# Four layers of attention on one core: sums spread by DMA, small matmuls at full width, and a new order of the steps

## The edit

Five things change. (1) In layers 0 and 2 the sums of each half of the queries are taken by themselves, four rows of 128; VectorE inverts them straight out of the bank, and four transfers of SyncE's queue copy each row to all 128 partitions, over the buffer of the sums. The gather, the high and low parts and the spreading matmul go. (2) In layer 3 and in the turns and the spread of layer 1, matmuls of 16, 17 or 32 rows or columns get 65 or 128, filled with zeros or neighbours that a scale of zero removes. (3) Layer 1's maxima are taken by half of the queries, and their shift row is turned and sent in four rounds instead of two. (4) The three square-root steps and the norm of layer 3 on GpSimd, and the scales on VectorE, get places of their own in the order. (5) The table of times is new, with a period of 177.157 instead of 205.571; the first four and the last three images have tables of their own.

```diff
+WIDE = HALF_C + 1
-PERIOD = 205.571
+PERIOD = 177.157
...
-        def begin(i):
...
+        def times(i):
+            if i < len(EARLY):
+                return EARLY[i]
+            return LATE[i - images] if images - i <= len(LATE) else TIME
+        def template(i):
+            return [(i * PERIOD + t, name, args) for name, axes in STEPS.items()
+                    for t, args in zip(times(i)[name], product(*axes))]
...
+        def max_place(k):
+            g, h, a, t, kh = k // (4 * T), k // (2 * T) % 2, k // T % 2, k // 2 % (T // 2), k % 2
+            return 2 * g + a, T // 2 * h + t, kh
...
-            def m_row(b, g):
...
+            def m_row(b, r):
+                sp.wait_ge(sem.chain, chain_left("m_neg", b, r))
+                for a in range(2):
+                    row = 32 * (r % 2) + T * a
+                    sp.dma_start(f32(qs[SHIFT_ROW::HEAD_ROWS, 2 * (r // 2) + a, half(r % 2)]),
+                                 f32(neg[row:row + T, r // 2, :])).then_inc(sem.m_row[r], 16)
...
-            def f_gather(b, layer):
...
+            def f_return(b, h, layer):
+                f = full(layer)
+                sp.wait_ge(sem.chain, chain_left("f_recip", b, h, layer))
+                for j in range(4):
+                    part = slice(h * HALF + j * C, h * HALF + (j + 1) * C)
+                    row = f_rz[32 * j:32 * j + 1, h, :].rearrange("a (x n) -> a x n", x=1)
+                    sp.dma_start(fsum[:, part], row.broadcast_to([1, C, C])).then_inc(f.row[h], 16)
...
-                if u == 1 and layer == 0:
-                    after(pool, (sem.f2.z, b.shift(-3), PER.f_z, 1),
-                          (sem.f0.z, b.shift(-1), PER.f_z, 1))
...
+                if kt == 1 and layer == 0:
+                    after(pool, (sem.f2.div, b.shift(-3), PER.f_div, h + 1),
+                          (sem.f0.div, b.shift(-1), PER.f_div, h + 1))
...
+            def f_recip(b, h, layer):
+                dve.wait_ge(f.z, b.at(PER.f_z, h + 1))
...
+                dve.reciprocal(f_rz[:, h, :], P_CHAIN[0:97, 0:C]).then_inc(sem.chain, 1)
...
             def f_divide(b, h, layer):
                 f, q = full(layer), half(h)
+                dve.wait_ge(f.row[h], b.at(PER.f_row, PER.f_row))
                 dve.wait_ge(f.num, b.at(PER.f_num, h + 1))
-                dve.wait_ge(f.rb, b.at(PER.f_rb, h + 1))
-                dve.tensor_tensor(f_num[:, q], f_num[:, q], P_CHAIN[:, :], ALU.mult)\
-                   .then_inc(sem.chain, 1)
+                dve.tensor_tensor(f_num[:, q], f_num[:, q], fsum[:, q], ALU.mult)\
+                   .then_inc(f.div, 1)
...
+            def m_turn(b, r):
+                pe.wait_ge(sem.m_both, b.at(PER.m_both, r + 1))
+                chain_free("m_neg", b, r)
+                mm(P_CHAIN[0:WIDE, 0:C], mx1[:, r % 2, :], mat("ident")).then_inc(sem.m_t, 1)
...
             def s_scores(b, r, u):
-                if u == 0 and r % 2 == 0:
-                    pe.wait_ge(sem.m_row, b.at(PER.m_row, 16 * (r // 2 + 1)))
+                if u == 0:
+                    pe.wait_ge(sem.m_row[r], b.at(PER.m_row, PER.m_row))
...
-                mm(P_CHAIN[:, :], spread_r[:, :], zrow[0:SPREAD, half(h)]).then_inc(sem.o_rb, 1)
+                mm(P_CHAIN[:, :], spread_r[:, :], zrow[:, half(h)]).then_inc(sem.o_rb, 1)
...
-            def f_sums(b, layer):
+            def f_sums(b, h, layer):
+                pe.wait_ge(f.sum, b.at(PER.f_sum, (T - 1) * (h + 1)))
...
                 for j in range(4):
-                    part = slice(j * N // 4, (j + 1) * N // 4)
-                    last = mm(P_CHAIN[32 * j:32 * j + 1, 0:N // 4], ones[:, 0:1], fsum[:, part])
+                    part = slice(h * HALF + j * C, h * HALF + (j + 1) * C)
+                    last = mm(P_CHAIN[32 * j:32 * j + 1, 0:C], f32(ones_r[:, 0:1]), fsum[:, part])
...
-            def f_spread(b, h, layer):
...
-                mm(P_CHAIN[:, :], ones_r[r, :], zrow[r, half(h)]).then_inc(f.rb, 1)
...
-                    last = mm(P_CHAIN[0:D3 + 1, 0:C + 1], ka[:, t, :], tm[:, t, 2 * D3:W3 + 1],
+                    wide = slice((D3 + 1) * t, (D3 + 1) * t + WIDE)
+                    last = mm(P_CHAIN[0:WIDE, 0:C + 1], ka_flat[:, wide], tm[:, t, 2 * D3:W3 + 1],
...
-                    last = mm(P_CHAIN[0:D3 + 1, tile(t)], t_dn[:, 4 * h + t, :], mat("ident"))
+                    wide = slice((D3 + 1) * (4 * h + t), (D3 + 1) * (4 * h + t) + WIDE)
+                    last = mm(P_CHAIN[0:WIDE, tile(t)], t_dn_flat[:, wide], mat("ident"))
```

More of the change, by code:

```diff
@@ L66 @@
[L66 to L73, removed]
@@ L174 @@
-    t_scale=[849.817],
-    t_turn=[862.257, 863.812],
-    t_turned=[850.439, 857.281],
-    t_out=[868.788, 872.209],
-    t_leave=[857.903, 865.989],
-    store=[910.151])
+    load=[0.01],
+    g_stat=[3.812],
+    g_average=[14.796],
+    g_var=[15.192],
+    g_apply=[18.225],
+    f_qk=[49.261, 528.502, 52.267, 531.391, 55.73, 533.891, 64.92, 538.671],
+    f_hi=[50.442, 529.766, 53.825, 532.572, 56.911, 535.071, 66.516, 539.852],
+    f_lo=[51.847, 531.171, 55.24, 533.977, 58.316, 536.476, 67.93, 541.257],
@@ new lines @@
+    f_value=[68.1, 541.482, 70.774, 543.843],
+    f_keep=[69.633, 542.702, 72.073, 545.062],
+    f_vlo=[70.86, 543.929, 73.339, 546.29],
+    f_max=[68.989, 542.371, 71.742, 544.732, 79.58, 546.802, 81.92, 548.867, 85.986, 551.053,
+        90.172, 553.439, 95.071, 557.465, 97.345, 559.851],
+    f_max_read=[69.783, 543.165, 72.536, 545.526, 80.644, 547.591, 82.709, 549.656, 86.901, 552.163,
+        91.087, 554.285, 96.069, 558.574, 98.134, 560.64],
+    f_shift=[84.205, 551.154, 100.005, 563.025],
@@ new lines @@
+    f_base=[90.637, 553.138, 120.642, 564.659],
+    f_based=[92.221, 553.695, 123.441, 565.91],
+    f_scores=[85.289, 542.716, 93.725, 556.233, 100.807, 558.125, 109.449, 562.615, 111.84, 564.766,
+        114.019, 568.898, 120.07, 572.467, 125.17, 579.025, 128.738, 581.264, 133.869, 587.732,
+        140.565, 594.344, 145.63, 596.955, 149.508, 601.499, 152.319, 604.252, 156.863, 610.227,
+        159.12, 612.459],
+    f_less=[92.993, 555.419, 95.479, 557.254, 101.828, 561.774, 110.499, 563.636, 112.89, 567.744,
+        116.94, 570.045, 124.031, 573.903, 126.317, 580.172, 130.174, 584.182, 139.464, 589.323,
+        143.322, 596.223, 146.881, 598.265, 151.449, 603.149, 153.661, 608.872, 158.121,
+        611.522, 161.843, 615.311],
@@ new lines @@
+    f_exp=[94.335, 556.133, 96.307, 558.104, 102.542, 562.488, 112.097, 564.459, 114.531, 569.41,
+        119.478, 574.471, 125.639, 579.537, 127.915, 584.246, 130.888, 590.715, 140.718,
+        593.619, 144.036, 596.936, 147.595, 602.09, 152.825, 604.764, 157.142, 610.738, 159.631,
+        612.971, 164.364, 617.268],
+    f_plo=[95.62, 557.418, 98.769, 561.789, 105.004, 565.255, 114.559, 567.728, 119.893, 571.872,
+        122.366, 576.933, 128.101, 581.999, 130.574, 587.945, 132.173, 592, 143.18, 596.081,
+        146.498, 600.636, 150.057, 607.286, 155.287, 608.522, 159.604, 613.2, 162.093, 616.666,
+        166.826, 619.73],
@@ new lines @@
+    f_add=[0.01, 0.01, 97.531, 559.329, 103.767, 564.018, 113.321, 566.491, 115.795, 570.635,
+        121.129, 575.696, 126.864, 580.762, 129.337, 585.471, 0.01, 0.01, 141.943, 594.844,
+        145.261, 598.161, 148.82, 603.57, 154.05, 606.049, 158.367, 611.963, 160.856, 614.436,
+        165.589, 618.493],
+    f_pv=[97.685, 558.822, 101.379, 563.187, 113.447, 568.326, 118.394, 573.383, 122.041, 578.453,
+        124.598, 583.163, 129.654, 589.631, 134.441, 592.103, 138.098, 594.916, 146.202,
+        600.801, 150.08, 603.555, 156.058, 609.654, 158.548, 611.882, 162.96, 616.185, 168.458,
+        620.344, 173.471, 621.068],
@@ new lines @@
+    f_move=[135.59, 593.127, 174.962, 622.092],
+    f_sums=[136.145, 605.956, 166.928, 624.762],
+    f_recip=[138.704, 606.976, 167.835, 626.187],
+    f_return=[139.604, 607.876, 168.735, 627.087],
+    f_divide=[172.771, 613.43, 175.646, 630.919],
+    p_stat=[178.162],
+    p_average=[182.529],
+    p_var=[183.776],
+    p_apply=[191.739],
+    p_qk=[193.033, 196.207, 202.493, 220.654],
+    p_hi=[194.214, 197.448, 204.839, 222.131],
+    p_lo=[195.619, 198.852, 206.254, 223.857],
+    p_value=[235.891, 238.363],
@@ new lines @@
+    p_keep=[237.45, 240.354],
+    stack=[229.044, 319.16],
+    m_max=[261.201, 265.36, 269.779, 277.291, 279.567, 281.4, 283.284, 285.255, 287.54, 289.931,
[6 rows of a table added]
+    m_max_read=[261.756, 265.916, 270.739, 277.846, 280.122, 281.956, 283.957, 285.935, 288.245,
[6 rows of a table added]
+    m_both=[305.321, 341.493, 394.737, 433.872],
+    m_turn=[306.466, 346.186, 395.883, 434.508],
+    m_neg=[307.145, 346.887, 396.562, 436.09],
+    m_row=[307.47, 348.291, 396.886, 436.414],
+    s_scores=[318.74, 320.573, 324.497, 328.375, 330.809, 335.139, 337.415, 341.45, 343.643, 346.744,
[6 rows of a table added]
@@ new lines @@
+    s_exp=[319.422, 322.239, 325.798, 329.057, 332.529, 335.821, 339.134, 342.567, 345.351,
```

(210 more changed lines are left out.)

839 lines of the change are left out of this document (704 added, 135 removed), and 188 rows, old and new, of tables (m_max, m_max_read, s_exp, s_scores).

## The program it belongs to

```python
# layer 0: group norm, one head of width 128 over 1024 tokens, projection, residual
attn = softmax(einsum('bnd,bmd->bnm', q, k) * C ** -0.5)
out  = einsum('bnm,bmd->bnd', attn, v) @ Wp.T + bp;  x = out + xn
# layer 1: group norm, 8 heads of width 16, projection, residual
attn = softmax(einsum('bhqd,bhkd->bhqk', q, k))
x = (attn @ v) @ wp.T + bp + x
# layer 2: instance norm, one head of width 128, residual
attn = softmax(einsum('bcq,bck->bqk', q, k) * C ** -0.5)
x = x + einsum('bck,bqk->bcq', v, attn)
# layer 3: linear attention with l2-normed Q, K of width 16
tailor_sum = 1.0 / (N + einsum('bnc,bc->bn', Qn, Kn.sum(-1) + EPS))
matrix_sum = value_sum[:, :, None] + einsum('bnm,bmc->bcn', Qn, einsum('bmn,bcn->bmc', Kn, V))
x = gamma * matrix_sum * tailor_sum[:, None, :]
```

## Baseline

| what | value |
|---|---|
| time, median of 3 runs | 6110.75 us (6108.04 to 6114.91) |
| span of the profiled execution | 6119.0 us |
| TensorE busy | 5733.8 us (94%), 28818 matmul records |
| VectorE busy | 4583.2 us (75%) |
| ScalarE busy | 4154.7 us (68%) |
| GpSimd busy | 3432.1 us (56%) |
| chain that ended last | TensorE 76%, VectorE 15%, ScalarE 3%, issue 2% |
| DMA engines' mean busy share, 1000 to 2000 us | 0.12 |

### Its profile

One profiled execution on the slowest core, in us unless ns is written; L12 is line 12 of the kernel. 1 busy time (PEld: TensorE's weight loads), 2 busy tenths in 40 slices (PEclk: granted clock), 3 DMA queues, 4 the chain that ended last, 5 costly groups with the idle time before them and its releaser, 6 DMA issues.

```text
span 6119.0 us, 81671 instructions
## 1 busy us (share of the span) xinstructions
PE 5733.8 (94%) x28818; PEld 2703.8 (44%) x28818; DVE 4583.2 (75%) x5748; ACT 4154.7 (68%) x5764; POOL 3432.1 (56%) x2739
## 2 busy tenths in 40 slices
PE   5789999999999999999999999999999999999885
PEld 2334444444444444444444444444444444444332
DVE  2677777877877778777777787777778777778642
ACT  2367777777777776777777777777777777777652
POOL 4336565556665655665555666555566655556333
PEclk7799999999999999999999999999999999999986
DMA  1011111011101101110101110110111011111100
GB/s 34 7 27 24 25 25 26 21 31 28 31 19 30 27 21 31 28 28 23 26 21 31 28 31 19 31 26 21 31 28 30 20 26 24 28 31 28 23 10 8
DMA packets 103479, 154.22 MB, mean 25 GB/s; under 512 B 63776, under 2 KB 66080, under 8 KB 102944
## 3 DMA queue, kind: packets, MB, share of 16 engines
q1 hardware_dynamic: 103072, 149.00, 10.9%
HBM read 18.13 MB, written 16.78 MB: 6 GB/s over the span
## 4 chain that ended last, share of the span: by engine, by line
PE 76%; DVE 15%; ACT 3%; issue 2%; POOL 1%; DMA 1%; SPq 1%; POOLq 0%; DVEq 0%; ACTq 0%
PE p_chain L1257 17%; PE p_max L1257 16%; PE p_sc L1257 12%; PE p_full L1257 11%; PE p_acc L1257 11%; PE p_head L1257 9%; DVE mx_half L1064 8%; DVE f2mx L1059 3%; ACT p L928 2%; DVE fp L1113 1%; DVE f0mx L1059 1%; ACT exact L835 0%; DVE x L1163 0%; POOL fsum L779 0%; DVE f_num L1131 0%
## 5 line engine op out<-in xcount | busy, mean ns | idle before, releaser
L1064 DVE TENSOR_REDUCE mx_half<-p_max 128x2 f32<-128x1024 f32 x2048 | 2508.6, 1225 | 882.7 <-PE p_max L1257 868.6
L928 ACT ACTIVATE p<-p_head 128x1024 f32<-128x1024 f32 x2048 | 2093.7, 1022 | 1001.0 <-PE p_head L1257 915.0
L758 POOL TENSOR_TENSOR fp_lo<-fp,fp_hi 128x512 fp32r<-128x512 f32 x1024 | 1319.8, 1290 | 866.7 <-ACT fp L892 866.5
L779 POOL TENSOR_TENSOR fsum<-fsum,fp 128x512 f32<-128x512 f32 x768 | 988.2, 1287 | 270.2 <-ACT fp L892 270.0
L1257 PE MATMUL p_acc<-p,v 128*17 128x512 f32 x8192 | 1080.0, 602 | 7.1 <-ACT p L928 7.0
L1257 PE MATMUL p_max<-ks,qs 63*128 63x512 f32 x4096 | 972.0, 471 | 79.5 <-DVE mx_half L1064 57.4
L1257 PE MATMUL p_head<-qs,ks 64*128 64x512 f32 x4096 | 966.0, 467 | 30.4 <-ACT p L928 17.9
L890 ACT ACTIVATE fp_hi<-fp 128x512 fp32r<-128x512 f32 x1024 | 642.8, 628 | 371.9 <-DVE fp L1113 293.6
L1257 PEld LDWEIGHTS p_max<-ks,qs 63*128 63x128 f32 x4096 | 386.8, 186 | 776.1 <-DVE mx_half L1064 614.4
L1257 PEld LDWEIGHTS p_head<-qs,ks 64*128 64x128 f32 x4096 | 385.9, 185 | 749.4 <-issue 412.2
L892 ACT ACTIVATE fp<-fp 128x512 f32<-128x512 f32 x1024 | 632.8, 618 | 0.0
(11 more groups left out here) (189 smaller groups left out, 8135.5 us busy)
## 6 DMA issues: line engine op xcount, KB each, us to landing
qs<-cq_hi SPq DMA_DIRECT2D x128, 256.0 KB, 4.7
ks<-ck_hi SPq DMA_DIRECT2D x128, 256.0 KB, 4.7
x_in<-x_dram SPq DMA_DIRECT2D x32, 512.0 KB, 3.4
qs<-cq_lo SPq DMA_DIRECT2D x64, 256.0 KB, 4.4
ks<-ck_lo SPq DMA_DIRECT2D x64, 256.0 KB, 5.1
out_dram<-x SPq DMA_DIRECT2D x32, 512.0 KB, 2.9
o<-o SPq DMA_DIRECT2D x256, 32.0 KB, 2.0
zrow<-rz SPq DMA_DIRECT2D x128, 16.0 KB
```

The source lines that it names most:

```text
L758: pool.tensor_tensor(fp_lo[u % 2][:, :], fp[u % 2][:, :], f32(fp_hi[u % 2][:, :]), ALU.subtract).then_inc(f.plo, 1)
L779: pool.tensor_tensor(dst, dst, fp[u % 2][:, :], ALU.add).then_inc(f.sum, 1)
L928: act.activation(p1[slot][:, 2 * pr:2 * pr + 2, :], P_HEAD[:, :].rearrange("p (e n) -> p e n", e=2), ACT.Exp, scale=float(DH) ** -0.5).the ...
L1064: dve.reduce_max(mx_half[:, pr, :, t, kh], P_MAX[:, :].rearrange("p (e n) -> p e n", e=2), AX.X)\
```

## On the chip

Change in run time: +11.6%.

| | before | after |
|---|---|---|
| time, median | 6112.8 us (6108.04 to 6114.91, 4 runs) | 6822.7 us (6815.29 to 6827.93, 4 runs) |
| ratio after / before | | 1.116, 95% interval 1.1144 to 1.1175 |
| span of the profiled execution | 6119.0 us | 6825.8 us |
| matmul records | 28818 | 29330 |

The change made the kernel 11.6% slower; forecast were 5920 us.

The account below looks back on a forecast made before the run. TensorE's work and order, busy 97% mid-run, were taken to set the time. From 6111 us, minus 115 us (3.7 per image over 31 periods), 30 us idle and about 45 us at the ends gives 5920 us, between 5840 and 6040.

Parts of the forecast that it names:

- the sum: TensorE's work per image: four places of the change add up to minus 3.7 us, 115 us over 31 periods.
- the way to the other side: Four spread transfers in SyncE's queue, sums' buffer taken until the division: 12 us per image added, about 6300 us; slower 0.08.
- The spreading matmul goes away: Layers 0 and 2: the matmul spreading the reciprocals goes, 64.2 us busy and 35.1 idle over the run, 3.1 per image.
- Sums plus 0.6: Sums take twice the instructions at half the columns; their 39.2 us may grow by half, plus 0.6 us per image.
- turn plus 0.8 us: The turn of the shifts runs four times instead of twice at 0.4 us each, plus 0.8 us per image.
- twelve shape changes at 0.17 us fewer: Full-shape layer-3 steps, turns and spreads save about twelve array-shape changes, estimated 0.17 us each, minus 2 us per image.
- Of the 5 us idle per image one goes: Mid-run on TensorE, the new order removes one of 5 us idle per image, 30 us in all.
- The ends recover 45 us: Filling and emptying the pipeline: own times for the end images should recover about 45 us.

## Looking back

### Why the prediction was wrong

The forecast was 5920 us, between 5840 and 6040; measured were 6822.7 us against 6112.8 before. Everything in the sum was work or idle time that TensorE itself gains or loses, and the cost that decided was priced only in the way to the other side.

**The main cause.** The reciprocals of layers 0 and 2 go to all partitions by four DMA transfers per half where one matmul did it before, and VectorE's division waits for them at an early place in its fixed order. From the first issue to the division it is 10.4 to 11.1 us, of which the four issues take 4.0 us; the kernel's order table leaves 5.6, 3.8 and 6.9 us in three of the four places per image (33 us in the fourth, which hardly ever waits), and VectorE waits for the rest: 4.9, 6.8 and 3.4 us. Over the run it stands 515.8 us in front of the divisions, and the maxima behind them, which free TensorE's banks, stand with it. With all transfers kept but the division not waiting, the kernel took 6298.5 us, 524 us less. With the divisions moved later in VectorE's order and the whole computation kept it took 6529.3 us, which brought the wait down to 206.1 us.

**The second part.** Without the transfers the kernel took 6037.6 us, another 261 us less than with the transfers and no wait. They fill SyncE's one queue: behind four of them the next issues take 1.9 to 2.8 us in place of 0.6, and the transfer that gathers layer 1's row sums, in the same queue, comes late; VectorE's wait for it is 205.1 us with the transfers and 14.8 us without. In the stretch read, the gather was issued 6.6 us later than the order table has it, against a wait of 6.3 us, so issue time alone can make the wait. Issuing the gather ahead of the six transfers that stack the next image's queries and keys gained nothing (6827.5 us): its wait fell to 10.4 us, but the next transfer of the same chain, the row of the inverted sums, was then issued 6.7 us late and held TensorE up 163.6 us over the run. Whether slower landing has a share in the 261 us stays open; another issuing engine was not tried. With one of each four transfers the kernel took 6038.8 us (a single run), as without any, so the cost lies in there being four, with their issues and bytes.

**Point by point.**

- *The spreading matmul goes away: minus 3.1 us per image.* Right that it goes, wrong that it goes for nothing. In its place stand waits of VectorE of 16.1 us per image for the spreads and 6.4 us for the gather. TensorE's idle time rose from 5.3 to 25.2 us per image, and its busy time by 5.3 us. This is the step that failed: the sum booked what left TensorE and put the wait for the transfers that replace it at zero.
- *If every spread holds TensorE up by 3 us, with four per image, about 6300 us.* This way to the other side named the place rightly, four transfers in SyncE's one queue, and the size too small: the transfers cost 24.8 us per image (205.9 against 181.1 without them). What it held to be blocked, the buffer of the sums, was not: GpSimd, which fills it, shows no wait for a division before a write there. Blocked was VectorE, which stands at the division and leaves TensorE's banks full, and the rest of SyncE's queue. Its sum is short as well: 12 us more and 3.1 not saved, over 31 periods on top of 5920, are about 6390 and not 6300. The chance of slower, 0.08, was far too low: the order table gives the planned distance from transfer to division, 3.8 to 6.9 us in three places, and it was not set against the time that four issues and a landing take.
- *Sums plus 0.6, turn plus 0.8 us, twelve shape changes at 0.17 us fewer: minus 3.7 us per image with the matmul.* Of the minus 3.7, 1.1 us was idle time before the spreading matmul; the terms of work come to −2.6 us, and without the transfers TensorE is busy 172.8 us per image against 175.4, −2.6 us. That the two agree is in part luck: the sums came out smaller than booked, and the shape changes weren't isolated. In the kernel after, the groups read (1024 records of sums of 128 columns, 256 of turns with 65 columns of weights):

```profile
L2054 PE MATMUL p_chain<-fsum,ones_r 128*1 128x128 f32 x1024 | 51.6, 273 | 0.3 <-POOL fsum L1581 0.3
...
L2054 PE MATMUL p_chain<-cw,mx 128*65 128x128 f32 x256 | 51.3, 282 | 0.2 <-DVE mx L1867 0.2
```

  The sums grew from 39.2 to 51.6 us, 0.4 us per image, and the turns from 25.4 to 51.3 us, 0.8 us per image. With the spreading matmul's 2.0 us that leaves −1.8 us for the shapes and the new order together; no run has the one without the other. In one row of the timeline the turn follows a full-array matmul 0.23 us later, where the 32-column turn of before came 0.50 us later:

```profile
3040.03 0.39 PE L2054 MATMUL p_sc<-f0q_hi,f0k_lo 128*128 128x512 f32 x1
3040.26 0.38 PE L2054 MATMUL p_chain<-cw,mx 128*65 128x128 f32 x2
3040.39 0.48 PE L2054 MATMUL p_full<-fp_hi,f0v_hi 128*128 128x512 f32 x1
```

- *Of the 5 us idle per image one goes.* Wrong even without the transfers: idle was 8.3 us per image there, so the period came out at 181.1 us against 180.7 before. TensorE's waits from 1000 to 5000 us in the run without the transfers:

```profile
PE p_max L2044 <- DVE mx_half L1850: 57.1, 111, 1.0
PE p_max L2044 <- DVE f0mx L1845: 30.9, 66, 1.1
PE p_sc L2044 <- DVE fp L1904: 22.0, 23, 1.0
```

  Before, the wait for mx_half had 20.6 us in this stretch and the one for f0mx 4.2. VectorE is busy 149.8 us per image there, 143.2 before, and the prediction left this work out: the reciprocals straight out of the bank alone take 121.4 us over the run, where the small ones of before with their high and low parts took 35.1. So TensorE waits for VectorE. This is read from two traces; no run tells VectorE's added work from the new order.
- *The ends recover 45 us.* Too small: the ends (the span less 31 periods, good to some 15 us) fell from 519 to 422 us without the transfers, 97 us, and to 444 us with them. So the whole gain of the rest of the change, 79 us, comes from the ends and none from the middle.

### What to carry to other kernels

When a value goes from one engine to another by a transfer in place of a matmul, write down for every consumer the time from the producer's end to the consumer's place in its engine's order, beside the time from the first issue of its group to the last landing (here 3.8 to 6.9 us planned, 10.4 to 11.1 taken); where the first is shorter, the wait is paid by everything that stands behind the consumer on that engine. Price the queue too, by the transfers that stand behind the new ones. If the transfers stay, move the consumer later in its engine's order first (6822.7 to 6529.3 us here).

### What the runs showed of the hardware that was not expected

**Holes cost twice.** After the stall of 5.73 us in the rows below, TensorE's granted clock is 0.50 from 3069.4 to 3073.0 us (1.00 from 3060.0 to 3063.7), the lower of its two levels (1.2 and 2.4 GHz), and matmuls that took 0.40 us take 0.63 us; from 3075 us it is 1.00 again. Timeline of TensorE in the kernel after:

```profile
3060.91 0.40 PE L2054 MATMUL p_sc<-f0q_hi,f0k_lo 128*128 128x512 f32 x1
...
3069.46 0.80 PE L2054 MATMUL p_sc<-f0q_hi,f0k_hi 128*128 128x512 f32 x1 [5.73 <-DVE fp L1908]
3070.06 0.63 PE L2054 MATMUL p_sc<-f0q_lo,f0k_hi 128*128 128x512 f32 x1
3070.48 0.63 PE L2054 MATMUL p_sc<-f0q_hi,f0k_lo 128*128 128x512 f32 x1
```

The granted clock from 1000 to 5000 us is 0.94 after, 0.97 with the division not waiting, 1.00 before and without the transfers. TensorE is busy 180.7 us per image after, 175.8 with the division not waiting and 172.8 without the transfers, for the same matmuls in the same order: the 7.9 us per image from the first to the last, or 245 us over 31 periods, are an estimate of what the slower clock takes. So of the 24.8 us per image that the transfers cost, 16.9 are idle time and 7.9 slow matmuls.

**Four transfers in a row are not four times one.** One 64 KB transfer lands 4.1 us after its issue, one of four in a row 6.3 us (medians), and issuing the one takes 0.53 us where the four take 4.0 us. In the stretch of layer 1's gather the three transfers behind them take 1.9 to 2.8 us to issue, and 0.6 us in the run without them.

**A wait that is removed comes back at the next step.** With layer 1's gather issued earlier, VectorE's wait for it fell by 195 us, TensorE's wait for the row that follows from it rose by 159 us, and the time stayed at 6827.5 us (6822.7 before that edit).
